# Attention and expert rows added into the output in DRAM, in place of a closing combination

## What was changed

- The output begins as a copy of x, made by four DRAM to DRAM transfers, and all parts are added to it there. The buffer expert_rows, the loads of x for the residual and the whole combination at the end are gone, and the fused turns run to the last tile.
- A stored normalised row carries its two weights as two more words (ROW = D + 2), so it is stored once the weights are known, and each gather brings them along.
- ScalarE evicts the expert result in four activations with a factor of each row, in place of one VectorE copy. One copy of the result is scaled for rows that are their token's first, the other for those that are its second, and the other rows of each are zero. Indirect DMAs that add put the first copy into the output in the turn itself and the second in the turn after. Rows with a zero factor are aimed at the place of a neighbour row in the same call, so that no token is met twice in a harmful way.
- One plain DMA that adds brings each attention tile (with bo) into the output, in the turn after.
- The inverse root of the RMS norm goes from one GpSimd pow to twelve small VectorE operations: a bit trick and three Newton steps.
- The one-hot matrices are laid out in pairs (j = 2) where eight lay side by side (j = 8).
- The two best experts are found in one pass over 64 tiles after all logits, where it was two passes over 32, the first in the middle of the loads.

```diff
-        order8 = spare[:, 0:512].bitcast(BF16).rearrange("p (r j) -> p r j", j=8)
+        order2 = spare[:, 0:P].bitcast(BF16).rearrange("p (r j) -> p r j", j=2)
-        which_row = [half_words(k).rearrange("p (r j) -> p r j", j=8) for k in (0, 1, 2)]
+        which_row = [half_words(k).rearrange("p (i r j) -> p i r j", i=4, j=2) for k in (0, 1, 2)]
...
# SyncE
-            for g in range(NG):
-                sp.wait_ge(s["xn_low"], g + 1)
-                sp.wait_ge(s["xn_high"], g + 1)
-                sp.dma_start(xn_t[:, g * G4:(g + 1) * G4, :], xn_all[:, g * G4:(g + 1) * G4, :]).then_inc(s["xn_written"], 16)
+            for k in range(INIT):
+                sp.dma_start(out_flat[k], x_flat[k]).then_inc(s["out_begun"], 16)
...
             load_piece(0, 1)
+            sp.wait_ge(s["xn_high"], NG)
+            sp.wait_ge(s["weighted"], 1)
+            for g in range(NG):
+                sp.dma_start(xn_t[:, g * G4:(g + 1) * G4, :], xn_all[:, g * G4:(g + 1) * G4, :]).then_inc(s["xn_written"], 16)
...
# GpSimd
+            def factors(u):
+                wait("y_evicted", u + 1)
+                wait("w_kept", u + 1)
+                nc.gpsimd.tensor_tensor(factor[:, :], row_w[:, :], second[:, bass.ds(u, 1), :, :].rearrange("p o w n -> p (o w n)"),
+                                        ALU.mult).then_inc(s["factor_ready"], 1)
+            def add_rows(which, name):
                 for n in range(US):
+                    k = which * US + n
                     nc.gpsimd.indirect_dma_start(
-                        out=expert_out[:, :], out_offset=bass.IndirectOffsetOnAxis(ap=places[:, n:n + 1], axis=0),
-                        in_=ysb[:, n, :], in_offset=None).then_inc(s["y_stored"], 16)
+                        out=out_rows, out_offset=bass.IndirectOffsetOnAxis(ap=places[:, k:k + 1], axis=0),
+                        in_=yab[:, which, n, :], in_offset=None, compute_op=ALU.add).then_inc(s[name], 16)
+            def add_attention(t):
+                wait("acc_done", t + 2)
+                nc.gpsimd.dma_start(ot[:, bass.ds(t, 1), :], ao[:, :].unsqueeze(1), accum_op=ALU.add).then_inc(s["attn_added"], 16)
+
+            def turn(i, base, first=False, ahead=2):
+                steps[0] = 0
+                wait("s_ps", i + 1)
                 nc.gpsimd.tensor_copy(kT[:, :, 0:WIN], kT[:, :, P:P + WIN]).then_inc(s["khalo_ready"], 1)
-                wait("xres_loaded", (t + 1) * 16)
-                nc.gpsimd.tensor_tensor(xres[:, :], xres[:, :], bo_b[:, :], ALU.add).then_inc(s["xres_ready"], 1)
+                if not first:
+                    wait("first_added", i * (16 * US))
+                    add_rows(1, "second_added")
+                if ahead >= 1:
+                    squares(i + 1)
+                factors(i)
+                if ahead >= 1:
+                    wait("factor_ready", i + 1)
+                    keep_weights(i + 1)
+                if ahead >= 2:
+                    wait("w_kept", i + 2)
+                    wait("gT_ps", i + 2)
+                    gather(i + 2, base)
+                if not first:
+                    wait("second_added", i * (16 * US))
                 next_places(i)
-                keys_and_x(i)
-                rms_norm(i + 1, base)
-                stage(i + 2)
-                expert_rows(i)
-                wait("gT_ps", i + 2)
-                gather(i + 2, base)
+                if not first:
+                    add_attention(i - 1)
+                if ahead >= 1:
+                    rms_norm(i + 1)
+                if ahead >= 2:
+                    stage(i + 2)
+                if not first:
+                    wait("attn_added", i * 16)
+                    pool.sem_inc(s["ao_free"], 1)
+                wait("y_free", i + 1)
+                wait("y_evicted", i + 2)
+                add_rows(0, "first_added")
...
# ScalarE
+            def expert_evicted(u):
+                act.wait_ge(s["y_ps"], u + 1)
+                act.wait_ge(s["y_free"], u + 1)
+                act.wait_ge(s["factor_ready"], u + 1)
+                for k in range(2):
+                    for n in range(US):
+                        last = copy(yab[:, k, n, :], FM[:, n * D:(n + 1) * D], scale=factor[:, k * US + n:k * US + n + 1])
+                last.then_inc(s["y_evicted"], 1)
...
                 keep_l(i)
-                gelu(i + 1, 1)
+                expert_evicted(i)
+                if more:
+                    gelu(i + 1, 1)
...
# VectorE
+            def inverse_root(t):
+                y, y_bits = rms[:, :], rms[:, :].bitcast(I32)
+                step(V.tensor_scalar(half_ms[:, :], ss[:, :], 0.5 / DH, 0.5 * RMS_EPS, ALU.mult, ALU.add), cur[0])
+                step(V.tensor_scalar(y_bits, half_ms[:, :].bitcast(I32), 1, None, ALU.logical_shift_right), cur[0])
+                step(V.tensor_scalar(y_bits, y_bits, -1.0, ROOT_BITS, ALU.mult, ALU.add), cur[0])
+                for k in range(3):
+                    step(V.tensor_tensor(root_t[:, :], half_ms[:, :], y, ALU.mult), cur[0])
+                    step(V.tensor_tensor(root_t[:, :], root_t[:, :], y, ALU.mult), cur[0])
+                    last = V.scalar_tensor_tensor(y, root_t[:, :], 1.5, y, ALU.subtract, ALU.mult)
+                    if k < 2:
+                        step(last, cur[0])
+                last.then_inc(s["rms_ready"], 1)
...
-                expert_evicted(i)
                 weights_low(i)
...
# TensorE, in the fused turn
                 hidden(i + 1, 2)
-                pe.wait_ge(s["y_evicted"], i + 2)
-                transpose_x(i + 2)
                 pe.wait_ge(s["l_kept"], i + 1)
-                transpose_qk(i + 1)
+                if ahead >= 1:
+                    transpose_qk(i + 1)
                 project_out(i)
...
+                    project_v(i + 1)
+                if ahead >= 2:
+                    pe.wait_ge(s["y_evicted"], i + 2)
+                    transpose_x(i + 2)
...
-            for t in range(MIXED, NT):
-                scores(t, False)
...
+            turn(NE - 1, NT - 2, False, False, ahead=1)
+            turn(NE - 1, NT - 1, False, False, ahead=0)
```

More of the change, by code:

```diff
@@ L44, in attention_and_experts @@
     UE = (ROWS // NE) // UNIT
[L45 to L48, removed]
+    assert TB == UE and B == NE and WIN * 2 == P and UE > 2 and US == TOPK
+    ROW = D + TOPK
     HP = 4
@@ L116, in attention_and_experts @@
         lsum = sb("lsum", [P, NU])
[L117 to L120, removed]
+        ao = sb("ao", [P, D])
+        xg = sb("xg", [P, US, ROW])
+        side = sb("side", [P, 2, 1024])
+        yab = side[:, 0, :].rearrange("p (w n d) -> p w n d", w=2, n=US)
         gTh, gTl = sb("gTh", [P, DC, UNIT], F32R), sb("gTl", [P, DC, UNIT], F32R)
@@ L123, in attention_and_experts @@
         hh, hl = sb("hh", [P, FCH, UNIT], F32R), sb("hl", [P, FCH, UNIT], F32R)
[L124 to L130, removed]
-        place = sb("place", [P, TOPK, NT], I32)
-        places = sb("places", [P, US], I32)
+        wr_sb = ao[0:NE, :]
+        stats = sb("stats", [P, 3, G4, 6])
+        mv = sb("mv", [P, 3, G4, 2])
+        rstd = sb("rstd", [P, 3, G4])
+        shift = sb("shift", [P, 3, G4])
+        place = sb("place", [P, TOPK, NT], I32)
+        tok_of = sb("tok_of", [P, ROWS // P], I32)
+        second = sb("second", [P, NT, 2, US])
+        target = sb("target", [P, NT, 2, US], I32)
+        places = sb("places", [P, 2 * US], I32)
+        factor = sb("factor", [P, 2 * US])
+        row_w = sb("row_w", [P, 2 * US])
         toks = sb("toks", [P, US], I32)
@@ L148, in attention_and_experts @@
         row_i = at[:, 0:P].bitcast(I32)
-        best = xy[:, 1].rearrange("p n d -> p (n d)")
-        m0, m1, key_max, gap, gap_e, total = [best[:, k * NT:(k + 1) * NT] for k in range(6)]
+        best = hf[:, 0, :]
+        m0, m1, rank0, rank1, gap_e, w0, w1, swap = [best[:, k * NT:(k + 1) * NT] for k in range(8)]
         key = arr(4).rearrange("p (n e) -> p n e", e=NE)
@@ L254, in load_group @@
             def load_group(g):
-                sp.dma_start(xn_all[:, g * G4:(g + 1) * G4, :], xt[:, g * G4:(g + 1) * G4, :]).then_inc(x_loaded[g], 16)
-            for g in range(2):
+                sp.dma_start(xn_all[:, g * G4:(g + 1) * G4, 0:D], xt[:, g * G4:(g + 1) * G4, :]).then_inc(x_loaded[g], 16)
+            for g in range(4):
                 load_group(g)
@@ L286, in _ @@
                 load_piece(0, k)
[L289 to L320, removed]
@@ L335, in _ @@
-            for r in range(OUT):
-                sp.wait_ge(stored[r], 16 * (GROUPS // OUT))
-            sp.wait_ge(s["xg_loaded"], 16 * US * NT)
+            with sp.Fori(1, NE) as e:
+                sp.wait_ge(s["w_split"], e * PIECES)
+                for k in range(2):
+                    load_piece(e, k)
+                for k in range(2):
+                    sp.wait_ge(s["w_split"], e * PIECES + k + 1)
+                    load_piece(e, k + 2)
+            sp.wait_ge(s["out_begun"], 16 * INIT)
@@ L339, in _ @@
```

(163 more changed lines are left out.)

315 lines of the change are left out of this document (119 added, 196 removed).

## The computation

```python
def attn(x, ...):                       # E = 256, H = 16 heads of D = 16, window W = 64
    q, k, v = heads(x @ wq + bq), heads(x @ wk + bk), heads(x @ wv + bv)
    q, k = rmsnorm(q, qn_w), rmsnorm(k, kn_w)
    scores = einsum('bhqd,bhkd->bhqk', q, k) / sqrt(D)      # masked to the window
    ...
    return (softmax(scores) @ v) @ wo + bo

def ffn(x, Wr, W1, W2):
    topk_vals, topk_idx = top_k(xf @ Wr.T, 2)
    w = softmax(topk_vals)
    sort_idx = argsort(topk_idx.reshape(-1))                # stable: expert after expert
    rev, sw = sort_idx // 2, w.reshape(-1)[sort_idx]
    chunks = xf[rev].reshape(8, -1, 256)                    # eight equal pieces
    eo = gelu(chunks @ W1) @ W2                             # one expert for each piece
    return zeros.at[rev].add(eo * sw[:, None])

xn = layernorm(x)
out = x + attn(xn, ...) + ffn(xn, Wr, W1, W2)
```

## Where the time went without the edit

| | before |
|---|---|
| median of 3 runs (lowest to highest) | 1586.74 us (1581.65 to 1587.46) |
| the profiled execution | 1587.16 us, span in the trace 1585.4 us |
| busy PE / PEld / DVE / ACT / POOL | 1436.9 / 1308.8 / 1147.2 / 1068.4 / 1003.9 us |
| chain that ended last | PE 64%, DVE 11%, issue 9%, DMA 5%, POOL 5%, ACT 4% |
| POOL, the inverse root with pow, L423 | 349.7 us, 64 times, mean 5463 ns |
| POOL, issue of one scatter, L458 | mean 1082 ns, 128 times |
| POOL, issue of one gather, L440 | mean 1069 ns, 128 times |
| DMA | 102.71 MB, mean 65 GB/s |

### Its profile

The page is one execution under the profiler, slowest core; times in us unless marked ns, Lnnn a source line. Parts: engine busy times, 40 slices in busy tenths (PEclk is TensorE's granted clock), DMA queues, the critical chain, the costliest instruction groups (busy, mean ns, idle before and its releaser), DMA issues.

```text
span 1585.4 us, 39918 instructions
## 1 busy us (share of the span) xinstructions
PE 1436.9 (91%) x14096; PEld 1308.8 (83%) x14096; DVE 1147.2 (72%) x1959; ACT 1068.4 (67%) x3246; POOL 1003.9 (63%) x956
## 2 busy tenths in 40 slices
PE   6767999999999999999999999999999999987443
PEld 5746998899988999899989998999989988987332
DVE  6685777777787777877787778777777787732677
ACT  4535776777777777777777777777877777732543
POOL 6305666766666666677767666767667667642674
PEclk9857999999999999999999999999999999989576
DMA  9501111100121112111111111111101021111666
GB/s 308 184 0 44 34 33 60 61 29 27 33 79 33 33 33 62 57 33 33 53 50 33 33 60 60 33 33 55 57 30 30 30 86 34 33 31 45 202 218 208
DMA packets 68560, 102.71 MB, mean 65 GB/s; under 512 B 7592, under 2 KB 50096, under 8 KB 68528
## 3 DMA queue, kind: packets, MB, share of 16 engines
q1 hardware_dynamic: 56240, 68.72, 13.3%
q0 software_dynamic: 12288, 33.57, 7.1%
HBM read 68.71 MB, written 33.55 MB: 65 GB/s over the span
## 4 chain that ended last, share of the span: by engine, by line
PE 64%; DVE 11%; issue 9%; DMA 5%; POOL 5%; ACT 4%; DVEq 0%; SPq 0%; POOLq 0%; ACTq 0%
PE ffn_ps L1153 17%; PE hidden_ps L1102 17%; PE attn_ps L1002 9%; PE scores_ps L1160 5%; DMA xy<-normed_rows,toks 3%; PE attn_ps L1178 3%; PE scores_ps L1139 3%; ACT scratch L600 2%; DVE nmax L863 2%; PE hidden_ps L1065 2%; PE hidden_ps L1088 2%; PE scores_ps L1167 1%; DVE raw L959 1%; POOL expert_rows L458 1%; PE scores_ps L1094 1%
## 5 line engine op out<-in xcount | busy, mean ns | idle before, releaser
L600 ACT ACTIVATE scratch<-scores_ps,nmax 128x128 f32<-128x128 f32 x1024 | 358.2, 405 | 14.3 <-DVE nmax L863 14.2
L423 POOL TENSOR_TENSOR rms<-rms,minus_half 128x32 f32<-128x32 f32 x64 | 349.7, 5463 | 5.4 <-POOL rms L422 0.2
L1102 PE MATMUL hidden_ps<-gTh,w1h 128*128 128x256 f32 x1024 | 308.9, 302 | 1.5 <-issue 1.5
L1153 PE MATMUL ffn_ps<-w2h,hh 128*128 128x256 f32 x1024 | 291.9, 285 | 1.8 <-DVE w2l L787 1.8
L1102 PE MATMUL hidden_ps<-gTl,w1h 128*128 128x256 f32 x1024 | 286.7, 280 | 0.0
L1102 PE MATMUL hidden_ps<-gTh,w1l 128*128 128x256 f32 x1024 | 286.5, 280 | 0.0
L1153 PE MATMUL ffn_ps<-w2h,hl 128*128 128x256 f32 x1024 | 285.8, 279 | 0.0
L1153 PE MATMUL ffn_ps<-w2l,hh 128*128 128x256 f32 x1024 | 285.6, 279 | 0.0
L576 ACT ACTIVATE hf<-hidden_ps 128x512 f32<-128x512 f32 x256 | 153.0, 597 | 156.3 <-PE hidden_ps L1102 149.4
L600 ACT ACTIVATION_READ_ACCUMULATOR scratch<-scores_ps,nmax 128x1 f32 x1024 | 251.1, 245 | 0.0
L1102 PEld LDWEIGHTS hidden_ps<-gTh,w1h 128*128 128x128 f32 x1024 | 193.6, 189 | 13.7 <-issue 13.7
(11 more groups left out here) (184 smaller groups left out, 3290.8 us busy)
## 6 DMA issues: line engine op xcount, KB each, us to landing
raw<-in_L_ffn_W_dram SPq DMA_DIRECT2D x32, 512.0 KB, 4.3
xn_all<-in_L_attn_x_dram SPq DMA_DIRECT2D x16, 512.0 KB, 8.7
normed_rows<-xn_all SPq DMA_DIRECT2D x16, 512.0 KB, 6.2
xres<-in_L_attn_x_dram SPq DMA_DIRECT2D x64, 128.0 KB
side<-expert_rows SPq DMA_DIRECT2D x16, 512.0 KB, 4.7
out_dram<-raw SPq DMA_DIRECT2D x32, 256.0 KB, 2.4
hf<-expert_rows SPq DMA_DIRECT2D x8, 512.0 KB, 4.4
xy<-expert_rows SPq DMA_DIRECT2D x8, 512.0 KB, 4.6
```

Of the source, the lines that this page charges most:

```text
L423: step(nc.gpsimd.tensor_tensor(rms[:, :], rms[:, :], minus_half[:, :].to_broadcast([P, 2 * H]), ALU.pow), base)
L600: ex = nc.scalar.activation(e_sb[:, u, :], S[:, jj, ag * P:(ag + 1) * P], ACT.Exp, bias=nmax[:, u:u + 1], accum_out=lsum[:, u:u + 1])
L1102: return MM(HB[:, q % 2, (f % 2) * UNIT:(f % 2 + 1) * UNIT], (w1h, w1l, w1h)[k][:, c, f * P:(f + 1) * P], (gTh, gTh, gTl)[k][:, c, :], sta ...
L1153: last = MM(FM[:, n * D:(n + 1) * D], h[:, c, rows], w[:, c, :], start=(c == 0 and k == 0), stop=(c == FCH - 1 and k == 2))
```

## Forecast, written ahead of the run

TensorE was taken to set the pace, with fused turns staying near 20.4 us. The sum was 1586.7 - 101 (tail) + 5 (first stage) + 6 (turns) = 1497 us; predicted 1498 us, 1480 to 1532 in 8 of 10 cases.

## Measured

The kernel now needs 2.6% more time.

The changed kernel takes 1627.16 us (median of four, 1625.36 to 1628.19) against 1585.96 us before. The ratio is 1.0257 (95% interval 1.0231 to 1.0282), so it is 2.6% slower. The profiled execution took 1628.19 us, with a span of 1626.5 us.

A forecast was written before the change was run, and what follows sets the result against it.

The forecast's parts named there:

- VectorE twelve small operations in place of GpSimd's 5.46 us pow, outside TensorE's way: In each fused turn: does not delay TensorE; with ScalarE's four new copies 0.1 us a turn, 6 us in all.
- The issue of an addition: In the last additions behind the fused turns: 1.08 us for each of two issues, landing near 3 us.
- The gain at the end: Behind the fused turns: a tail of about 185 us becomes 84 us of turns and additions, so 101 us go.
- the forecast's last turn of 14 us and 9 us of additions: At the kernel's end: a last turn without work ahead, some 14 us, then about 9 us until the last additions land.
- The first stage: Before the fused turns: one-hots may save some 5 us, but the first gather waits for later row stores; 5 us net loss.
- The named way to the other side: In every turn: slow-landing DRAM additions make GpSimd hold back VectorE and TensorE by 1.8 us, about 1610 us; slower overall 0.04.

## Looking back

### Why the prediction was wrong

**The main cause: GpSimd's multiplication and VectorE's copies of the inverse sums run at the same time, and the copies are not done until the multiplication is over.** The two copies took 0.61 us in a turn before and mostly 2.15 us after (1.78 in some turns). TensorE then stood some 1.5 us in every turn before the transposes of these sums. With one wait added, which starts the multiplication only when the copies are made, and with no work taken out, the kernel took 1543.1 us in place of 1627.2. That is 84 us, twice the 41 us by which the change lost; the copies were back at 0.29 us each, TensorE's wait was down to 0.2 us a turn, and a plain turn went from 22.7 to 21.2 us. This wait makes the changed kernel 2.7% faster than the one before (ratio 0.9735, 0.9703 to 0.9766).

The Trainium skill, page "SBUF — State Buffer", section "SBUF: two separate sides", says that VectorE and GpSimd share a port pair as an exclusive lock, that whichever starts first gets it and "the other fully blocks", and that VectorE's fp32 copies from SBUF to SBUF are among the operations that take it. The traces agree with the block: a copy of 64 x 256 from SBUF went from 0.29 to as much as 1.76 us and ended just behind the multiplication, while a copy out of PSUM beside the multiplication, in the run with the added wait, kept its 1.22 us. They do not agree with who is blocked, by the starts that they show: the first copy began about 0.13 us ahead of the multiplication and waited all the same. The same page warns that such copies starve GpSimd's own issue of DMAs; the issue of the attention's addition took 1.0 us with the copies beside it, in the changed kernel and with the added wait, so no run here shows that. The runs show that the copies stand still beside the multiplication and what that costs; that a port is the reason rests on the Trainium skill.

**The step that failed** is "VectorE twelve small operations in place of GpSimd's 5.46 us pow, outside TensorE's way", with 0.1 us for each turn, ScalarE's new copies included. The turns grew by 2.26 us each (20.88 to 23.14), 133 us over 59 turns, where 6 us stood in the sum. Each operation's own time was taken, and not when it would now run. The 5.46 us pow had kept the multiplication behind the copies; with the pow gone the multiplication moved onto them. Nothing in the list of what was added or removed shows this; only the order of two engines on the time line does.

**The length of the chain counts, but less.** GpSimd now issues two additions of 1.6 us each before the squares, and VectorE's twelve root steps (0.23 us each from start to start) stand before the inverse sums. Six of these steps left out, 1.36 us a turn, gave back 28 us or 0.45 us a turn, and the copies were still blocked. The squares moved ahead of the additions gave back 61 us, and there the copies were short again. A plain turn was 21.2 us in that run, the same as with the added wait, which leaves the chain as long as it is. So once the copies are out of the multiplication's way, the chain at this length costs a plain turn nothing that shows; most of the 23 us between the two runs lie in the turns at a change of expert.

**The issue of an addition was mis-sized.** It was taken as 1.08 us, by the plain scatter. It measured 1.6 us, and the addition landed 3.8 us after the start of its issue, against the 2.8 to 3.0 us of a gather.

**The gain at the end was right in kind and too large.** 101 us were forecast; from the maxima of turn 59 to the end 85.4 us went. The four turns from 59 on took 22.7, 22.7, 22.7 and 20.9 us where 20.4 were put, 7.4 us more. From the last maxima to the end it took 29.9 us, about 7 more than the forecast's last turn of 14 us and 9 us of additions. Those 9 us held one round of two issues and a landing; there are two rounds, because the second copy's additions wait for the first's, and each took 5.6 to 5.7 us (two issues of 1.6 us, of which the later landed 3.7 us after its start).

**The first stage was wrong in sign.** 5 us more were forecast, by rows stored only when the weights are known, near 95 us, and 28 to 44 us for storing them; 6.9 us less came. The storing began at 89.8 us and was done at 121.3, so it took 31.5 us, near the low end. The gather did wait for it, as forecast, and was issued at 122.4 us; before, it was issued only at 129.5, because it waited for the places. With the paired one-hot products (277 ns against 415) and the work around them the places were known by 114 us, 13 us earlier than before, where 5 us were allowed for.

**The named way to the other side is not what happened.** It gave 1610 us by additions that land too late. The time came out near it by luck: the trace of the changed kernel shows no wait of GpSimd for an addition's landing, and the added wait, which touches no addition, removed the loss. The danger was real all the same: with ScalarE's copies of the expert result 1.2 us later the kernel took 1675.4 us, and GpSimd waited 38.7 us for landings in 1000 us.

**What stays open.** With the added wait a plain turn is 21.2 us, 0.8 over before, and the kernel is 45 us above the forecast of 1498. About 0.6 us is waits before the attention's output product (27.6 us in 46 turns; before, 1.6 us in 48). Moving ScalarE's copies did not close that gap, and the transposes of x that the change took from that place were not put back in a run. Another 0.2 us is in the 48 steps of the expert product, for which no cause was found.

### What to carry to other kernels

When an operation leaves an engine, look on the time line at what it had kept apart: what comes behind it on that engine starts earlier, and may now meet an operation of another engine that it can't run beside. Here these were a copy from SBUF to SBUF on VectorE and a multiplication of two SBUF tensors on GpSimd. Look for such pairs, and keep them apart with a wait if one of them is on the path; a delay off the path was worth 84 us in 1627. And price a DMA that adds from its own issue and landing (1.6 and 3.8 us here), not from the plain one.

### What the runs showed of the hardware that was not expected

- A VectorE copy of 64 x 256 f32 from SBUF to SBUF takes 0.29 us alone and up to 1.76 us beside a GpSimd multiplication of 128 x 512. The multiplication shows 1.45 us there and 1.05 behind the added wait, but that need not be the copy's doing: with the squares moved ahead no such copy runs beside it, only the same DMA issue ahead of it, and it shows 1.46 us.
- A copy is slowed before the multiplication's start in the trace: of a pair that started 0.69 us ahead of it and needed 0.6, the first took 0.84 us and the second 1.44 us, to the multiplication's end. What holds the first is open.
- An indirect DMA that adds 128 rows of 1 KB takes 1.6 us to issue on GpSimd, against 1.0 to 1.1 us for the same scatter or gather without the addition.
- The layout of the bf16 one-hots cost TensorE: with pairs in place of eights a 128 x 128 product went from 415 to 277 ns on average, while VectorE built them as fast as before (685 ns against 685 to 691). The granted clock is not the reason. In a stretch at 1.00 a product took 413 ns before (101.5 to 104.5 us) and 218 after (97 to 102 us), and in stretches at 0.50 it took 414 (105 to 125 us) and 308 (104 to 113 us).
